# Output projection by tile, recurrence products in halves, side work dealt out anew, sums of exponentials in PSUM

### What is the reference?

```python
xn = layernorm(x)
# a gated linear recurrence over the 512 tokens of each sequence
xc  = causal_depthwise_conv(xn)                  # 4 taps
r, i = sigmoid(xc @ W_r.T + b_r), sigmoid(xc @ W_i.T + b_i)
a   = sigmoid(log_a) ** (8 * r)
hs  = scan(h = a * h + sqrt(1 - a * a) * i * xc)
out = hs @ W_out.T
s   = out * rsqrt(mean(out * out) + 1e-6) * gamma
# two layers of windowed attention and a gated MLP
y = xn
for l in range(2):
    q, k, v = split(shift_token(y) @ wqkv[l])    # 8 heads of 64
    q, k = rotary_xpos(l2norm(q) * qs[l], l2norm(k) * ks[l])
    o = local_attention(q, k, v)                 # windows of 64, each sees itself and the one before
    y = y + o @ wo[l]                            # 512 -> 128
    h = layernorm(shift_token(y)) * g[l] + b[l]
    a, gate = split(h @ w1[l] + b1[l])           # 128 -> 2 * 341
    y = y + (a * gelu(gate)) @ w2[l] + b2[l]
return x + s * silu(y)
```

### What does the change do?

The output projection handles one tile per turn (128 columns) in place of two tiles in every second turn, and takes the two halves of bank 2's first 256 columns by turns. In layer 1 the product of the recurrence with W_out, its gamma product and its square run as two halves of two tiles, in consecutive turns, in columns 256 to 511 of bank 2. The moment sums too use those columns and move from between the scores and the transposes of P to the head of the turn, ahead of the projection of q and k. The sums of the exponentials go into the first columns of the score banks, where the scores have been read, and the scores of the next tile wait for the reciprocal (`s_rd`) in place of the exponentials (`s_e`). `side_free` goes; each piece has its own waits. The other engines' programs are reordered to fit.

```diff
-        den = sb("den", [128, 8])
+        def den(s):
+            return ps[:, 3 + s, 0:512:128]
...
         def moments(m, bank):
-            first, second = ps[:, bank, 0:128], ps[:, bank, 128:256]
+            first, second = ps[:, bank, 256:384], ps[:, bank, 384:512]
...
# TensorE, sims
                 if n:
-                    e.wait_ge(s_e, 2 * n)
+                    e.wait_ge(s_rd, 2 * n)
...
-            def proj(l, b, u, bank):
+            def proj(l, i):
+                n = l * NT + i
+                b, t = divmod(i, TPB)
+                m = l * NB + b
+                e.wait_ge(s_o, n + 1)
+                if i == 0:
+                    e.wait_ge(s_wc, 2 * l + 2)
+                    if l == 0:
+                        e.wait_ge(s_wts, 32)
+                        e.wait_ge(s_x, 3)
+                elif t % 2 == 0:
+                    e.wait_ge(s_xadd, n // 2)
+                if t == 0 and b and l == 0:
+                    e.wait_ge(s_x, min(b + 3, NB))
+                elif t == 0 and b and l:
+                    e.wait_ge(s_osq, 2 * min(b, NB - 2))
+                elif t == 1 and b:
+                    e.wait_ge(s_var, m)
+                elif t == 3 and l:
+                    e.wait_ge(s_osq, 2 * min(b, NB - 3) + 1)
                 for c in range(4):
-                    k = mm(ps[:, bank, 0:256], wo[:, l, c, :], oT[:, c, u * 256:u * 256 + 256], c == 0, c == 3)
+                    k = mm(ps[:, 2, t % 2 * 128:t % 2 * 128 + 128], wo[:, l, c, :], oT[:, c, t * 128:(t + 1) * 128], c == 0, c == 3)
                 k.then_inc(s_wo, 1)
...
+            def rec_out_half(b, u):
+                e.wait_ge(s_hs, b + 1)
+                if u:
+                    e.wait_ge(s_xadd, 2 * (NB + b) + 2)
+                a = seq(A, b)
+                for t in range(2):
+                    k = mm(ps[:, 2, 256 + t * 128:384 + t * 128], a[:, u * 256 + t * 128:u * 256 + (t + 1) * 128], wr[:, 2, :])
+                k.then_inc(s_mmo, 1)
...
# TensorE, the order within a turn
                 for i in range(NT + 4):
                     if i == 3:
                         turn_qk(l, 1)
+                    if (b := hit(i, 10)) is not None:
+                        sums(l, b, 2)
                     if l < i < NT:
                         qk_proj(l, i)
+                    for b in due(i, -3, {0: -1, 1: -1, 2: TURN[2]}) if l == 0 else ():
+                        ...
+                        ln_turn(b, 2)
                     if l and (b := hit(i, 8)) is not None and b < NB - 2:
-                        side_free(l, i - 1)
-                        rec_out(b)
+                        rec_out_half(b, 0)
+                    if l and (b := hit(i, 9)) is not None and b < NB - 2:
+                        rec_out_half(b, 1)
...
-                    if (b := hit(i, 10)) is not None:
-                        side_free(l, i - 1)
-                        sums(l, b, 2)
                     if 0 <= i - 3 < NT:
                         turn_p(l, i - 3)
...
-                    if (b := hit(i, 5)) is not None:
-                        side_free(l, i - 1)
-                        e.wait_ge(s_o, l * NT + 4 * b + 2)
-                        proj(l, b, 0, 2)
-                    if (b := hit(i, 7)) is not None:
-                        side_free(l, i - 1)
-                        e.wait_ge(s_o, l * NT + 4 * b + 4)
-                        proj(l, b, 1, 2)
+                    if l == 0 and i == 6:
+                        proj(l, 0)
+                    if 0 <= i - 5 < NT and (l or i != 5):
+                        proj(l, i - 5)
...
# ScalarE
             def exps(l, i, s):
-                if n:
-                    e.wait_ge(s_rd, 2 * n - 1 + s)
                 e.wait_ge(s_nm, 2 * n + s + 1)
                 for g in range(4 * s, 4 * s + 4):
                     k = act(P[:, g, :], ps[:, 3 + s, (g % 4) * 128:(g % 4 + 1) * 128], ACT.Exp,
-                            bias=nm[:, g:g + 1], accum_out=den[:, g:g + 1])
+                            bias=nm[:, g:g + 1], accum_out=den(s)[:, g % 4:g % 4 + 1])
...
+            def rec_square_half(b, u):
+                e.wait_ge(s_oa, 2 * b + u + 1)
+                if b:
+                    e.wait_ge(s_osum, b)
+                act(xnb[:, u * 256:u * 256 + 256], ps[:, 2, 256:512], ACT.Square).then_inc(s_osq, 1)
...
# ScalarE, the order within a turn: square_mean, ln_keep and the recurrence's square stand now
# around square(l, i), before keep_o; before they stood behind norm_rt or ahead of keep_p.
# The recurrence's Ln (rec_root1) runs a turn ahead of its Exp (rec_root2).
...
# VectorE
-                e.reciprocal(rden[:, 4 * s:4 * s + 4], den[:, 4 * s:4 * s + 4]).then_inc(s_rd, 1)
+                e.reciprocal(rden[:, 4 * s:4 * s + 4], den(s)).then_inc(s_rd, 1)
...
+            def rec_gamma_half(b, u):
+                e.wait_ge(s_mmo, 2 * b + u + 1)
+                ...
+                e.tensor_tensor(a, ps[:, 2, 256:512].rearrange("p (t d) -> p t d", t=2), gam[:].unsqueeze(1).to_broadcast([128, 2, 128]),
                                 ALU.mult).then_inc(s_oa, 1)
...
# VectorE, the order within a turn: proj_add for both halves behind row_max (turns 4b+6 and 4b+8);
# before, the second half stood at the head of turn 4b+8. variance moves to the head of its turn.
# GpSimd (layer 0): the layernorm's apply and shift a turn later, its shift in two turns.
# SyncE: shift_v ahead of shift_h2.
```

More of the change, by code:

```diff
@@ L356, in sums @@
                 for j in range(4):
-                    k = mm(ps[32 * j:32 * j + 32, bank, 0:256].rearrange("p (k n) -> p k n", k=2), avg,
+                    k = mm(ps[32 * j:32 * j + 32, bank, 256:512].rearrange("p (k n) -> p k n", k=2), avg,
                            slots[:, m % 2:m % 2 + 2, j * 128:(j + 1) * 128])
@@ L365, in w1_mean @@
                     e.wait_ge(s_wc, 2 * l + 1)
-                mm(ps[:, 2, 8:8 + HID], gpart[l].to_broadcast([128, 128]), w1h[h]).then_inc(s_wm, 1)
+                mm(ps[:, 2, 136:136 + HID], gpart[l].to_broadcast([128, 128]), w1h[h]).then_inc(s_wm, 1)
             def bias1(l):
@@ L396, in up_gate @@
                 elif j < 2:
-                    e.wait_ge(s_e, 2 * (l + 1) * NT - 1 + j)
+                    e.wait_ge(s_rd, 2 * (l + 1) * NT - 1 + j)
                 else:
@@ L488, in tensor @@
                         turn_qk(l, 1)
+                    if (b := hit(i, 10)) is not None:
+                        sums(l, b, 2)
                     if l < i < NT:
                         qk_proj(l, i)
+                    for b in due(i, -3, {0: -1, 1: -1, 2: TURN[2]}) if l == 0 else ():
+                        if b == 2:
+                            e.wait_ge(s_wc, 2)
+                        else:
+                            e.wait_ge(s_xadd, 2 * b - 4)
+                        ln_turn(b, 2)
                     if l == 0 and i == 1:
@@ L502, in tensor @@
                         turn_qk(l, i - 2)
-                    for b in due(i, -4, {0: -1, 1: -1, 2: TURN[2]}) if l == 0 else ():
-                        e.wait_ge(s_x, b)
-                        side_free(l, i - 1)
-                        ln_turn(b, 2)
                     if 0 <= i - 4 < NT:
@@ L512, in tensor @@
                         if l:
-                            e.wait_ge(s_osq, NB - 1)
+                            e.wait_ge(s_osq, 2 * (NB - 1))
                         up_in(l, 0, 0)
@@ L516, in tensor @@
                         if l:
-                            e.wait_ge(s_osq, NB)
+                            e.wait_ge(s_osq, 2 * NB)
                         up_in(l, 0, 1)
-                    if (b := hit(i, 10)) is not None:
-                        side_free(l, i - 1)
-                        sums(l, b, 2)
                     if 0 <= i - 3 < NT:
@@ L560, in tensor @@
                         sims(l, 0)
+                proj(l, NT - 1)
                 for b in range(NB + 3):
@@ L603, in rec_decay, with rec_root1 @@
                 act(seq(B, b), seq(B, b), ACT.Exp, scale=half, bias=half).then_inc(s_dec, 1)
-            def rec_root2(b):
+            def rec_root1(b):
                 w = wk[b % 2]
@@ L608, in rec_root2 @@
                 act(w, w, ACT.Ln, scale=-1.0, bias=one).then_inc(s_rt0, 1)
+            def rec_root2(b):
+                w = wk[b % 2]
                 e.wait_ge(s_rt0, b + 1)
@@ L612, in rec_square @@
             def rec_square(b):
-                e.wait_ge(s_oa, b + 1)
+                e.wait_ge(s_oa, 2 * b + 2)
+                e.wait_ge(s_osum, b)
+                act(xnb, ps[:, rec_bank(b), :], ACT.Square).then_inc(s_osq, 2)
+            def rec_square_half(b, u):
+                e.wait_ge(s_oa, 2 * b + u + 1)
                 if b:
                     e.wait_ge(s_osum, b)
-                act(xnb, ps[:, rec_bank(b), :], ACT.Square).then_inc(s_osq, 1)
+                act(xnb[:, u * 256:u * 256 + 256], ps[:, 2, 256:512], ACT.Square).then_inc(s_osq, 1)
             def rec_rms():
@@ L715, in keep_o @@
                 if b:
```

(71 more changed lines are left out.)

10 lines of the change are left out of this document (1 added, 9 removed).

### What does the profiler show before the change?

One profiled execution on the slowest core, in us unless ns is written; L12 is line 12 of the kernel. 1 busy time (PEld: TensorE's weight loads), 2 busy tenths in 40 slices (PEclk: granted clock), 3 DMA queues, 4 the chain that ended last, 5 costly groups with the idle time before them and its releaser, 6 DMA issues.

```text
span 1318.8 us, 38533 instructions
## 1 busy us (share of the span) xinstructions
PE 1243.0 (94%) x13930; PEld 988.6 (75%) x13931; DVE 1077.5 (82%) x1906; ACT 1155.4 (88%) x3561; POOL 1157.5 (88%) x856
## 2 busy tenths in 40 slices
PE   8999999999999998999988999999999999999997
PEld 4877787777777777666667777777777777777776
DVE  7888888888888785799888888888888888884777
ACT  5889999999999998777768999999999999998886
POOL 5899999999999988489788999999999999995776
PEclk9999999999999999999989999999999999999999
DMA  5222223323222222110011222222222222111223
GB/s 166 54 62 70 73 73 79 78 73 82 77 74 62 62 62 42 30 56 1 0 38 40 54 56 54 56 50 57 54 54 54 54 54 53 46 46 34 75 78 96
DMA packets 64125, 78.52 MB, mean 60 GB/s; under 512 B 7873, under 2 KB 38145, under 8 KB 63937
## 3 DMA queue, kind: packets, MB, share of 16 engines
q1 hardware_dynamic: 63936, 76.06, 22.8%
HBM read 21.72 MB, written 4.26 MB: 20 GB/s over the span
## 4 chain that ended last, share of the span: by engine, by line
PE 44%; ACT 33%; issue 13%; DVE 7%; POOL 3%; ACTq 0%; DVEq 0%; POOLq 0%
PE ps L220 35%; ACT P L687 18%; PE ps L287 6%; ACT sqk L661 4%; ACT qT L708 3%; ACT Vn L701 2%; ACT PT L677 2%; DVE nm L1045 2%; DVE t L1015 2%; DVE t L1026 2%; POOL hxr L1310 1%; PE ps L297 1%; ACT B L603 1%; PE ps L300 1%; ACT side L616 1%
## 5 line engine op out<-in xcount | busy, mean ns | idle before, releaser
L687 ACT ACTIVATE P<-ps,nm 128x128 f32<-128x128 f32 x1024 | 363.9, 383 | 0.0
L220 PE MATMUL ps<-wqkv,hT 128*128 128x512 f32 x1152 | 322.0, 417 | 19.7 <-DVE t L1015 17.4
L1310 POOL TENSOR_TENSOR P<-P,rden 128x512 f32<-128x512 f32 x256 | 291.2, 1148 | 40.6 <-DVE rden L1052 38.7
L1310 POOL TENSOR_TENSOR t<-t 128x1024 f32<-128x1024 f32 x128 | 306.9, 2397 | 11.4 <-DVE t L1015 8.3
L220 PEld LDWEIGHTS ps<-wqkv,hT 128*128 128x128 f32 x1152 | 208.6, 189 | 84.0 <-DVE t L1015 38.4
L1310 POOL TENSOR_TENSOR t<-t,rr 128x1024 f32<-128x1024 f32 x128 | 244.2, 1907 | 15.2 <-ACT rr L670 14.9
L687 ACT ACTIVATION_READ_ACCUMULATOR P<-ps,nm 128x1 f32 x1024 | 229.4, 224 | 0.0
L1026 DVE TENSOR_TENSOR t<-ps,tabl 128x512 f32<-128x512 f32 x256 | 164.7, 685 | 65.3 <-ACT sqk L661 63.5
L1310 POOL TENSOR_TENSOR hxr<-hxf,hxr 128x512 fp32r<-128x512 f32 (+1 forms) x93 | 127.5, 1401 | 67.6 <-ACT hxr L745 67.6
L1045 DVE TENSOR_REDUCE nm<-ps 128x4 f32<-128x512 f32 x256 | 174.0, 682 | 10.0 <-PE ps L220 10.0
L677 ACT ACTIVATE PT<-ps 128x1024 f32<-128x1024 f32 x128 | 131.0, 1023 | 47.2 <-PE ps L287 45.8
(11 more groups left out here) (148 smaller groups left out, 2478.5 us busy)
## 6 DMA issues: line engine op xcount, KB each, us to landing
Vs<-Vn SPq DMA_DIRECT2D x224, 128.0 KB, 2.3
B<-rows SPq DMA_DIRECT2D x32, 256.0 KB, 3.1
side<-in_x SPq DMA_DIRECT2D x17, 256.0 KB, 3.1
A<-X SPq DMA_DIRECT2D x16, 256.0 KB, 2.5
norm<-X SPq DMA_DIRECT2D x32, 128.0 KB, 2.2
norm<-X SPq DMA_DIRECT2D x32, 127.8 KB, 2.4
hsh<-X SPq DMA_DIRECT2D x31, 128.0 KB, 2.3
hsh<-X SPq DMA_DIRECT2D x31, 127.8 KB, 2.4
```

The costliest lines, as they stand in the source:

```text
L220: return e.matmul(o, lhsT, rhs, start=start, stop=stop, skip_group_check=True)
L687: k = act(P[:, g, :], ps[:, 3 + s, (g % 4) * 128:(g % 4 + 1) * 128], ACT.Exp, bias=nm[:, g:g + 1], accum_out=den[:, g:g + 1])
L1310: return e.tensor_tensor(o, a, b_, op)
```

### How fast was the old version?

| | before |
|---|---|
| time, median of 3 | 1324.37 us |
| the profiled execution's own time | 1320.6 us |
| its span | 1318.8 us |
| TensorE (PE) busy | 1243.0 us (94%), 13930 instructions |
| VectorE (DVE) busy | 1077.5 us (82%), 1906 |
| ScalarE (ACT) busy | 1155.4 us (88%), 3561 |
| GpSimd (POOL) busy | 1157.5 us (88%), 856 |
| chain that ended last | PE 44%, ACT 33%, issue 13%, DVE 7%, POOL 3% |
| exponentials (ACT, x1024) | 363.9 us busy, 383 ns each |
| reads of the accumulator (ACT, x1024) | 229.4 us busy, 224 ns each |

### What was predicted before the run?

No engine has room in a turn of 8.16 us, TensorE least. About 0.5 us per turn relieved against 0.26 added, a quarter of the rest kept (0.07 per turn, 9 us), gives 1315 us, range 1290 to 1334.

### What happened to the run time?

New time over old: 0.9722, so faster.

The kernel with the change takes 1287.79 us (median), the kernel before, run beside it, 1324.91 us. The ratio is 0.9722, 95% interval 0.9687 to 0.9757: 2.8% faster, 37 us. Each median of four counts one slow run (1730.34 us of the kernel after, 2419.59 us of the kernel before), and the ratio leaves these out.

The account below looks back on a forecast made before the run.

Parts of the forecast that it names:

- Two narrow projections: On TensorE, eight passes of 128 columns per tile cost 1.16 us; two tiles 2.32 against 1.89, 27 us if all shows.
- The turns without a projection: Two light turns of four get a projection each; with GpSimd's slack of 0.44 us, a quarter of the relief stays, 9 us.
- net relief of 0.27 us: Per turn, what is left of 0.5 us taken off the path after 0.26 us added by narrow passes and halved recurrence work.
- The turn with both a pair's projection and a recurrence product: Between two head transposes, 1.89, 1.16 and 0.46 us of waiting become 1.16 and 0.58: 1.3 to 1.7 us less.
- The moment sums were to leave the loop: Their 0.64 us between the scores and the transposes of P, for which ScalarE idled 0.71 us, goes in one turn of four.
- The scores' new wait for the reciprocal: The second reciprocal ended at 904.42 us, before the copy of qT at 904.69 that the scores awaited anyway: no cost.
- The sums kept in PSUM: On ScalarE, sums of the exponentials in PSUM may shorten the accumulator reads a little; counted as nothing.
- GpSimd as the limit on what comes back: GpSimd, busy 378.5 of 400 us in layer 1, has only 0.44 us of slack, so a quarter of the relief is kept.

### Why was the prediction wrong: direction right, size missed?

The forecast was 1315 us with a range of 1290 to 1334; measured were 1287.8 us. The direction was right, and the gain was four times as large (37 us against 9).

The main cause of the measured outcome: the output projection in every turn gives TensorE work where it had run out of it. Between the transposes of P and the products for the next q and k, TensorE must wait until VectorE has read the old q and k out of their banks. In the kernel before, turns without a projection stood idle there (about 0.65 us in every second turn of layer 1, and in one turn in four of layer 0), while turns with two tiles' projection spent 1.54 us there and found VectorE done. One tile's projection takes 0.81 us from start to start, so most of it falls into that wait. TensorE's busy time stayed at 1243 us, and its idle time fell from 75.8 to 40.4 us, which is the gain; 26 us of it go when the spreading goes.

With the projection put back into pairs every second turn, one turn later than before the change, and all else as in the changed kernel, the time was 1314.0 us: 26 us of the 37 were lost. TensorE idled 73.0 us again, waiting for VectorE to read q and k (25.7 us against 5.4), for the reciprocal (13.6 against 5.9) and for GpSimd's scaled P (10.4 against 5.6). With two tiles' projection in the old turns, as passes of 256 columns or of 128, the times were 1342.3 and 1341.9 us; in layer 0 a new wait for the add into X takes part in that, but in layer 1, where that wait is 0.16 us per sequence or none, the mean turn was 8.20 and 8.21 us, as before the change (8.22), against 7.84 in the changed kernel. So it is the spreading over the turns and not the shape of the passes.

Not explained by it is the largest wait that went, TensorE's for ScalarE's copy of the transposed q (qT), which the scores read (29.7 us before, 2.3 after). It was halved by the sums in PSUM alone (13.6), and stayed away both with these sums back in SBUF (3.0) and with the projection in pairs (1.6); which other part removed it stays open.

Point by point:

- Two narrow projections, of one tile and 128 columns each, were to cost 0.43 us more than a wide one, 27 us over all turns, if all of it showed. This step failed. The cost was taken from the duration of a recurrence product of that shape (1.16 us for eight passes), set beside a wide projection's 1.89 us. The recorded durations overlap with what follows: one tile's eight passes are recorded as 1.06 us, but from their start to the next product's start are 0.81 us, and 1.54 for the pair. Two tiles one behind the other, in sixteen narrow passes, took 1.71 us: 0.16 us more than the pair, some 10 us over 64 pairs in place of 27, and the kernels with sixteen narrow and with eight wide passes in the same turns took the same time (1341.9 and 1342.3 us). The Trainium skill, "TensorE: Matmul & The Clock Gate", section "Back-to-back issue gap", has the gap of successive matmuls grow with the columns; the trace agrees, with 0.10 us per pass of 128 columns and 0.19 of 256.
- The turns without a projection were to get heavier by one each, and GpSimd had only 0.44 us of slack, so only a quarter of the net relief of 0.27 us, 0.07 us per turn, was to remain. This step failed, and it missed most. The turns gained 0.23 us each in layer 0 (7.88 to 7.65) and 0.38 in layer 1 (8.22 to 7.84). Of the eight kinds of step only two became longer, 7.33 to 7.73 in layer 0 and 7.82 to 8.12 in layer 1. (A step is the time from one turn to the next, by its place among the four turns of a sequence, in two layers.) The light turns had a wait where the projection went, and the 0.38 us gained in layer 1 are most of GpSimd's 0.44, not a small part. The relief of 0.27 us kept whole would have given 35 us, close to the measured 37; but that sum would have been right partly by luck, as it held the overpriced passes, left out the empty stretch, and counted somewhat too much relief in the heavy turn.
- The turn with both a pair's projection and a recurrence product was to get 1.3 to 1.7 us shorter. It became 1.1 us shorter, 8.88 to 7.77. Of the right kind, somewhat smaller.
- The moment sums were to leave the loop, 0.64 us once per sequence. The step that held them became 0.85 us shorter in layer 0 (8.46 to 7.61), while the step that holds them now became 0.40 longer (7.33 to 7.73); in layer 1 the first became 0.30 us longer and the second 0.49 shorter. How much of it is theirs stays open: with the sums put back between the scores and the transposes of P the kernel took 1363.6 us, but 52.5 us of that was a new wait, of the projection for the variance, in the same bank, and some 20 us (an estimate) TensorE's lower clock behind it.
- The scores' new wait for the reciprocal was to cost nothing. About right: TensorE's waits for it come to 5.9 us in 8 waits in the whole changed kernel.
- The sums kept in PSUM were counted as nothing. Wrong in the kernel before, nearly right in the changed one. Alone, this part took the time to 1308.1 us, 13.5 us less: the exponentials start every 0.30 us in place of 0.34, 0.32 us per turn for eight. Taken out of the changed kernel, the time was 1288.9 us, 1 to 5 us more, which the intervals of the two runs do not tell from nothing. The Trainium skill, "ScalarE: Activation LUTs", section "Step-by-step: what each stage is for", says that ScalarE reaches PSUM faster than SBUF as a destination, and "Perfetto Trace Analysis", section "Optimizing Scalar/DVE Operations", puts its access at about 93 ns for SBUF and 51 for PSUM; these runs agree, with 0.04 us less per exponential.
- GpSimd as the limit on what comes back: it was seen rightly that it has little room (94.6% busy in layer 1 before). It is 96.8% busy now and 48% of the chain; but 0.25 us per turn of layer 1 are still left, as its own busy time per turn fell too (from 7.78 to 7.59 us, by these shares and the mean turns). The limit came later than assumed.

Open: the share of the recurrence's halves and of the new place of the moment sums by themselves. With everything but the by-tile projection (pairs one turn later) the kernel took 1314.0 us, no better than the 1308.1 us of the kernel before with only the sums in PSUM; so as they stand these parts bring little without it. The by-tile projection alone in the kernel before was not run: all of bank 2 is used there by the recurrence product while a tile's result would wait in it.

### What carries over to other kernels?

Work added to an engine's queue is priced by where it lands: look, in each kind of turn, for the wait that follows the place, since a piece about as long as the wait is nearly free, while one twice as long in every second turn pays in that turn and leaves the wait standing in the next. Price pipelined matmuls from start to start, not by their durations. Gains on different engines don't add up: 13.5 us from a shorter step on ScalarE became 1 to 5 us once another part had taken ScalarE off the chain.

### What did the runs show of the hardware?

- An exponential of 128 x 128 with `accum_out` starts every 0.34 us with the sum going to SBUF and every 0.30 us with it going to PSUM, though the records of the exponential itself get longer (383 to 422 ns in the mean). It held in both directions: PSUM in place of SBUF in the kernel before, and SBUF in place of PSUM in the changed one.
- Passes of float32 products with 128 x 128 weights (two to a product) start 0.10 us apart for 128 columns and 0.19 us for 256, so halving the columns costs little: 1.71 us in sixteen narrow passes against 1.54 in eight wide ones.
- Behind a wait of 2.1 us in each of 13 turns TensorE's granted clock fell (0.50 to 0.51, the lower of its two levels, in the six stretches read), and nine products that take 2.33 us at full clock took 3.8 to 3.9; behind waits of 1.5 us the clock read 1.00 and they took 2.34.
